# Scores and contexts of an attention unit in whole blocks instead of alternating halves

**Profiler page.** The page is one execution under the profiler, slowest core; times in us unless marked ns, Lnnn a source line. Parts: engine busy times, 40 slices in busy tenths (PEclk is TensorE's granted clock), DMA queues, the critical chain, the costliest instruction groups (busy, mean ns, idle before and its releaser), DMA issues.

```text
span 469.0 us, 10587 instructions
## 1 busy us (share of the span) xinstructions
PE 376.7 (80%) x3670; PEld 258.2 (55%) x3677; DVE 346.5 (74%) x872; ACT 211.4 (45%) x466; POOL 142.1 (30%) x149
## 2 busy tenths in 40 slices
PE   2565787881487777898999999999999989548991
PEld 1344565671244444676655665665664778436881
DVE  4999998988788999679677787787776544753551
ACT  1578886726168778776112132232232221235440
POOL 1065000020557776402012421421421410061432
PEclk9989977965579999999999999999999999959997
DMA  8984553051125463162021121121120102241010
GB/s 300 420 325 163 225 206 123 2 180 47 31 62 216 157 178 125 58 211 107 1 92 42 49 92 42 51 91 34 59 91 31 61 1 92 90 143 49 25 36 22
DMA packets 16895, 50.77 MB, mean 108 GB/s; under 512 B 2072, under 2 KB 6304, under 8 KB 14800
## 3 DMA queue, kind: packets, MB, share of 16 engines
q1 hardware_dynamic: 13984, 42.46, 25.1%
q0 software_dynamic: 2864, 7.68, 5.4%
HBM read 43.44 MB, written 6.69 MB: 107 GB/s over the span
## 4 chain that ended last, share of the span: by engine, by line
PE 56%; DVE 19%; issue 8%; ACT 7%; POOL 5%; DMA 3%; SPq 0%; DVEq 0%; ACTq 0%; POOLq 0%
PE bank L948 16%; PE bank L1160 8%; PE bank L964 6%; PE bank L1034 5%; PE bank L975 3%; DVE mx L1443 3%; PE bank L989 2%; PE bank L654 2%; POOL y_rows L589 2%; PE bank L807 2%; PE bank L1013 2%; PE bank L999 2%; POOL xg L582 2%; ACT W L1193 1%; PE bank L725 1%
## 5 line engine op out<-in xcount | busy, mean ns | idle before, releaser
L1654 DVE TENSOR_TENSOR roped<-bank,cst 128x512 f32<-128x512 f32 x96 | 61.1, 685 | 29.2 <-PE bank L948 28.2
L601 POOL TENSOR_TENSOR WE<-WE,wT 128x512 f32<-128x512 f32 x32 | 41.7, 1331 | 109.3 <-DMA WE<-_L_ffn_expert_masks_dram 109.3
L948 PE MATMUL bank<-XNT_hi,AW_hi 128*128 128x512 f32 x96 | 42.1, 438 | 0.0
L948 PE MATMUL bank<-XNT_lo,AW_hi 128*128 128x512 f32 x96 | 38.0, 396 | 0.0
L948 PE MATMUL bank<-XNT_hi,AW_lo 128*128 128x512 f32 x96 | 37.6, 392 | 0.0
L1323 ACT ACTIVATE qrT<-bank 128x512 f32<-128x512 f32 x16 | 8.7, 595 | 62.1 <-PE bank L975 62.1
L964 PE MATMUL bank<-roped,MW 128*64 128x512 f32 x128 | 31.0, 605 | 0.0
L1034 PE MATMUL bank<-VW,ctxT 128*128 128x256 f32 x128 | 30.7, 385 | 0.0
L582 POOL DMA_INDIRECT xg<-x_rows,owner_b x23 | 22.9, 996 | 23.8 <-DVE owner_b L420 14.9
L1317 ACT ACTIVATE prob<-prob 128x512 f32<-128x512 f32 x16 | 10.1, 632 | 44.3 <-DVE prob L1664 44.3
L948 PEld LDWEIGHTS bank<-XNT_hi,AW_hi 128*128 128x128 f32 x96 | 18.2, 189 | 19.4 <-issue 11.4
(11 more groups left out here) (298 smaller groups left out, 895.0 us busy)
## 6 DMA issues: line engine op xcount, KB each, us to landing
raw<-in_L_ffn_w_dram SPq DMA_DIRECT2D x8, 1536.0 KB, 6.6
fold<-in_L_xattn_fold_dram SPq DMA_DIRECT2D x8, 1024.0 KB, 5.5
WE<-_L_ffn_expert_masks_dram SPq DMA_DIRECT2D x8, 1024.0 KB, 5.4
kv<-in_keys_values_dram SPq DMA_DIRECT2D x8, 656.0 KB, 7.5
yg<-y_rows SPq DMA_DIRECT2D x8, 256.0 KB, 4.9
x_tok<-pay SPq DMA_DIRECT2D x8, 256.0 KB, 2.2
X<-in_x_dram SPq DMA_DIRECT2D x4, 256.0 KB, 9.5
ctx_sb<-in_ctx_dram SPq DMA_DIRECT2D x1, 768.0 KB, 18.0
```

Of the source, the lines that this page charges most:

```text
L601: pool.tensor_tensor(WE[:, e], WE[:, e], wT[:], ALU.mult).then_inc(WE_ready, 1)
L948: mm = pe.matmul(bank[g][:], a[:, k, c * P:(c + 1) * P], b[:, k, g * 512:(g + 1) * 512], start=k == 0 and i == 0, stop=k == 1 and i == 2)
L1654: ins = dve.tensor_tensor(roped[n][:, r, :].rearrange("p (b s) -> p b s", s=S), src, cst[:, None, at:at + S].to_broadcast([P, 8, S]), ALU. ...
```

**Starting point.**

- median of 3 runs: 472.94 us (470.81 to 474.08)
- profiled execution, its own time: 470.81 us
- span of its profile: 469.0 us
- granted TensorE clock, mean: 0.917 of full speed
- PE busy: 376.7 us (80%)
- VectorE (DVE) busy: 346.5 us (74%)
- ScalarE (ACT) busy: 211.4 us (45%)
- GpSimd (POOL) busy: 142.1 us (30%)
- chain that ended last, share of PE: 56%
- of it L948 / L964 / L975 / L989 / L1013 / L999: 16 / 6 / 3 / 2 / 2 / 2%

**Task.**

```python
q_big = rope(einsum('bshk,hkq->bshq', (hidden_q @ Wq.T).reshape(B, S, 16, 128), w_kc_q))
kv_r = rope(kv_c)
q_r = einsum('bshq,hqr->bhsr', q_big, W_qr)
k_r = einsum('bld,hdr->bhlr', kv_r, W_kr)
attn = softmax(einsum('bhsr,bhlr->bhsl', q_r, k_r))
ctx_c = einsum('bhsl,bld->bhsd', attn, kv_r)
ctx = einsum('bhsd,hkd->bhsk', ctx_c, w_kc_kv)
out = ctx @ Wo.T
```

**Modification.** On TensorE scores(u) and contexts(u - 1) each run whole, one after the other; the second half of each still waits for the first, by a wait now inside the loop. turn_probs(u - 1) moves behind project(u + 1, 1), in the last unit behind project_out(0). On VectorE rope(u + 1, 2) moves from between the halves of less_max(u) to behind them, and rope(u, 5) from before by_sum(u - 1, 0) to between its halves.

```diff
-            def settled(n):
+            def settle(mm, n):
+                mm.then_inc(first_half, 1)
                 pe.wait_ge(first_half, n)
                 pe.sem_inc(pe_waited, 1)
...
-            def scores(u, part):
-                if part == 0:
-                    pe.wait_ge(qrT_ready, 2 * u + 4)
-                    pe.wait_ge(s_less, 2 * u + 4)
-                    pe.sem_inc(pe_waited, 1)
-                else:
-                    settled(2 * u if u else 1)
-                for b in range(part * NT, part * NT + NT):
+            def scores(u):
+                pe.wait_ge(qrT_ready, 2 * u + 4)
+                pe.wait_ge(s_less, 2 * u + 4)
+                pe.sem_inc(pe_waited, 1)
+                for b in range(2 * NT):
+                    if b == NT:
+                        settle(mm, 2 * u if u else 1)
                     for h in range(2):
                         at = half(h, b // NT) * S
                         mm = pe.matmul(...)
-                mm.then_inc(first_half if part == 0 else s_ready, 1)
+                mm.then_inc(s_ready, 1)
...
-            def contexts(u, part):
-                if part == 0:
-                    pe.wait_ge(probT_ready, 2 * u + 2)
-                    pe.sem_inc(pe_waited, 1)
-                else:
-                    settled(2 * u + (3 if u < NU - 1 else 2))
-                lo, hi = (0, NT) if part == 0 else (NT, 0)
-                for n in range(part * NT // 2, (part + 1) * NT // 2):
+            def contexts(u):
+                pe.wait_ge(probT_ready, 2 * u + 2)
+                pe.sem_inc(pe_waited, 1)
+                for n in range(NT):
+                    if n == NT // 2:
+                        settle(mm, 2 * u + (3 if u < NU - 1 else 2))
+                    lo, hi = (0, NT) if n < NT // 2 else (NT, 0)
...
-                mm.then_inc(first_half if part == 0 else c_ready, 1)
+                mm.then_inc(c_ready, 1)
...
                 to_keys_middle(u)
                 if u + 1 < NU:
                     project(u + 1, 0)
-                if u:
-                    turn_probs(u - 1)
-                if u + 1 < NU:
                     project(u + 1, 1)
                 else:
                     pe.wait_ge(ctxT_ready, 2 * NU - 2)
                     project_out(0, 0, NU - 2)
-                for part in range(2):
-                    scores(u, part)
-                    if u:
-                        contexts(u - 1, part)
+                if u:
+                    turn_probs(u - 1)
+                scores(u)
+                if u:
+                    contexts(u - 1)
...
-            for n in range(3):
-                rope(0, n)
+            rope(0, 0)
+            rope(0, 1)
             for u in range(NU):
-                for n in (3, 4, 5):
+                for n in (2, 3, 4):
                     rope(u, n)
                 if u:
                     by_sum(u - 1, 0)
+                rope(u, 5)
+                if u:
                     by_sum(u - 1, 1)
                 else:
                     ternary()
...
-                less_max(u, 0)
-                if u + 1 < NU:
-                    rope(u + 1, 2)
-                less_max(u, 1)
+                for h in range(2):
+                    less_max(u, h)
```

More of the change, by code:

```diff
@@ L1091, in _ @@
             project_out(3, 0, NU - 2)
-            for part in range(2):
-                contexts(NU - 1, part)
+            contexts(NU - 1)
             pe.wait_ge(ctxT_ready, 2 * NU + 2)
```

**Forecast.** The prediction took TensorE as the limit where the change acts, with DVE mattering only at the fifth projection's rope wait; +3.6 + 1.2 - 1.0 = +3.8 us gave a forecast of 476.5 us, range 473.2 to 480.0.

**After the run.** Slower: a run takes 1.1% more time than it did.

The changed kernel takes 475.53 us (median of 4 runs, 474.6 to 475.82); the kernel before, with one more run beside it, takes 471.88 us (466.83 to 474.08). Some executions fall in a slower state, and the ratio on record, 1.0112 with a 95% interval of 1.0064 to 1.0162, compares the fast ones alone: about 5.3 us slower. It is not the quotient of the two medians above, 1.0077 or 3.7 us, which rest on four runs each, and those of the kernel before lie far apart. Beside the later experiments the kernel before had a median of 470.40 us (25 runs) and 469.84 us (13 runs), and 25 executions of the changed kernel have one of 475.62 us, so that some 5 us is the better figure for the loss. The profiled execution took 474.75 us, its span is 472.8 us.

The account below looks back on a forecast made before the run.

Parts of the forecast that it names:

- The exposed waits: TensorE, scores and contexts: halves run back to back expose both waits, twice 0.4 us, about +0.8 us per unit.
- The credit of 0.2 us a unit for the old rope wait: Middle units, fifth projection: scores end earlier, so the old wait for the third rope, some 0.2 us, goes away.
- VectorE's later rope mostly covered in middle units: Third rope runs about 1.4 us later, after both less_max halves; TensorE's own delay covers most of this in middle units.
- Unit 0: First unit: scores do not end earlier, so the fifth projection waits about 1.2 us more.
- Unit 7: Last unit: project_out covers the 0.75 us wait for the probabilities, scores end about 1.0 us sooner; -1.0 us.
- The sum: Whole kernel: +3.6 us for six middle units, +1.2 for unit 0, -1.0 for unit 7, making +3.8 us.
- The way to the other side: Drain within one bank group costs less than in unit 0, rope waits vanish; units gain 0.2 us each, last 1: 471 us.

**Why the prediction held in its range and fell short in its size.**

The main cause of the measured outcome is that each product, scores and contexts, now runs as one block whose second half waits for the completion of the first half, with nothing between them to cover the wait. That costs 0.42 us a wait and 0.84 us a middle unit (18.52 us instead of 17.68 us), 5.0 us over six steps. The ratio of the changed kernel was 1.0112. With whole blocks alone in the kernel before, and nothing else changed, the loss was the same (ratio 1.0101, 18.53 us a unit). With the waits taken out of the changed kernel, where the second half of each product repeats the operands and banks of the first, so that half of the scores are of the wrong head, little was lost (1.0026); with VectorE's old order beside that, nothing (1.0000, 17.71 us a unit).

Three timeline rows of the kernel before, which the second point below reads; VectorE's subtraction in the first half of less_max, the last matmul of the third projection, and the third rope:

```profile
296.80 0.69 DVE L1664 TENSOR_TENSOR prob<-bank,s_stat 128x512 f32<-128x512 f32 x1
...
297.19 0.40 PE L948 MATMUL bank<-XNT_hi,AW_lo 128*128 128x512 f32 x1
...
297.62 1.29 DVE L1654 TENSOR_TENSOR roped<-bank,cst 128x512 f32<-128x512 f32 x2
```

- **The exposed waits, forecast at +0.8 us a middle unit: right.** It was read from unit 0, where nothing stands between the two score halves even before the change, and this was a sound place to read it. In the changed kernel scores and contexts take 2.84 us instead of 2.03 us. The middle step grew by 0.84 us.
- **The credit of 0.2 us a unit for the old rope wait: wrong; this is the step that failed.** The prediction said that "the old wait there, worth some 0.2 us, goes away", as if the wait ahead of the fifth projection came from less_max standing before the rope. It didn't. In the kernel before the third rope starts at 297.62, as soon as the last matmul of the third projection ends (297.19 + 0.40 = 297.59), although VectorE was done with the first half of less_max by 297.49 (296.80 + 0.69). While the rope takes its 1.29 us, TensorE gets through the fourth projection and then has to wait for it. So the wait is set by the third projection and the rope alone, and the changed kernel shows it again with the same 0.42 us; the three projections take 4.63 us in either kernel, with VectorE's old order put back too. The forecast had a net 0.8 - 0.2 = 0.6 us a unit. With 0.84 instead of 0.6 us for six steps the middle units make +5.0 us, not +3.6 us.
- **VectorE's later rope mostly covered in middle units: right, and shown.** With VectorE's order put back alone, the middle step stays at 18.52 us. But the order is not harmless: alone on the kernel before it makes the middle step 18.80 us and the kernel 1.7% slower (0.97 to 2.5%). Alone, whole blocks cost 0.85 us a unit and VectorE's order 1.12 us; together they cost 0.84 us. With the scores in one block, less_max starts 1.2 us ahead of the third projection instead of 0.15 us behind it, so both its halves are over 0.17 us before the rope has its input. That 0.17 us is all the slack there is: with the waits taken out of the changed kernel VectorE's order was on the chain again, and cost 0.23 us a unit (17.94 against 17.71 us).
- **Unit 0, forecast at +1.2 us: right in kind, 1.1 us measured** (17.39 against 16.29 us), with the fifth projection idle for 1.07 us before the rope.
- **Unit 7, forecast at -1.0 us: right.** The last stretch fell from 20.95 to 20.00 us. It is the only gain of the change. The prediction gave it to TensorE's order, project_out ahead of the transposes, and held that moving by_sum touches nothing that ends last. But VectorE's order alone, on the kernel before, got the gain too (19.88 us), as did TensorE's order with VectorE's old one (19.99 us), so either is enough. Where the halves alternated right behind the moved transposes, with both orders changed, it was lost again (20.97 us).
- **The sum.** +5.0 + 1.1 - 1.0 is +5.2 us before rounding, against a forecast of +3.8 us and 5.3 us by the ratio. The time itself, 476.5 us forecast and 475.53 us measured, came out closer than the change did, and that is partly luck: the forecast stood on 472.94 us for the kernel before (with +3.8 us that makes 476.7, not 476.5), whose many later runs had medians of 470.40 and 469.84 us. The change was placed most likely within 1% (0.63); the measured ratio of 1.0112 lies just outside that, where the forecast had 0.33, and its interval on both sides.
- **The way to the other side,** that the waits would cost less than in unit 0 and TensorE would gain at the ropes, happened in neither half: the waits cost as much as in unit 0, and the rope wait stayed.

The Trainium skill, "Perfetto Trace Analysis", section "Tensor Engine Instruction (MATMUL, LD_WEIGHTS)", says that the reported end of a matmul is estimated, and that the semaphore is updated only after PSUM has acknowledged the writes, and then has to propagate. The trace agrees: the first half's last matmul ends by the profile 0.18 us before the second half can start, although the engine waits for nothing but itself. What the wait costs is more than this gap: the halves start 0.87 us apart (294.56 to 295.43) where a half took 0.47 us before.

**What to carry to other kernels.**

A wait of TensorE on its own last matmul costs little in any one place, here 0.42 us, but it is free if other ready work stands between the two; before merging interleaved pieces into blocks, look for waits inside them, and for one place in the trace where they already stand bare: here unit 0 priced all the others. Before crediting a change with an old wait, check what started the instruction that was waited for: if it started the moment its own input was ready, a shorter path elsewhere gives nothing back. When a change touches two engines that feed the same step, time each part alone and both together: costs of 0.85 and 1.12 us together made 0.84 us.

**What was not expected of the hardware.**

Some executions have one or two pauses of TensorE, of roughly a microsecond or more, in the small matmuls of scores or contexts, always called "issue", with no releaser. In the changed kernel it came once:

```profile
276.17 0.40 PE bank L1012 x25
276.56 1.18 issue
277.74 0.38 PE bank L1012 x7
```

Five of the eight traces have such a pause, between 0.75 and 1.7 us, in unit 2 or unit 5 (the one with alternating halves put back has both); the kernel before, the one with whole blocks alone and the one with VectorE's order alone have none. The traces say what goes with it. TensorE stops at one of two places of its instruction stream, ahead of about the 4824th or the 6104th of its recorded instructions, the sequencer's included, 1280 apart, whatever the matmul there is. And a DMA packet of 16 KB of the kind "instruction", one of those that bring the program's code, ends late: it ended 1.25 to 1.6 us before TensorE went on in all six pauses (in the changed kernel at 276.39, work went on at 277.74), and 4.5 to 6.0 us before TensorE came to the same place wherever it didn't stop there (in the kernel before at 273.01, for 277.50). So TensorE most likely waits for its code; that is an inference from eight traces, no run varies it, and why the packet is late stays open, as does whether the change makes it more frequent.

The pause isn't needed for the result: the steps without it add up to +5.2 us. The profiled execution of the changed kernel also reached the middle key product of unit 0 3.6 us sooner than that of the kernel before (232.92 against 236.5 us), in a part of the program that the change leaves alone. So the two spans differ by 3.8 us only: 5.2 us of the stage and 1.4 us that the pause added, less these 3.6 us, and 0.8 us more behind the stage.
